# Another order of transfers for a second cross-attention, GpSimd's splits paced by normalisations, and the first batch's probabilities copied earlier

### What does this kernel compute?

```python
def _L1_xattn_ref(hidden_states, encoder_hidden_states, Wq, Wk, Wv, Wo, gq, gk):
    scale = 1.0 / np.sqrt(D)                       # D = 128, H = 16 heads, Skv = 257
    q = (hidden_states @ Wq).reshape(B, Sq, H, D)
    k = (encoder_hidden_states @ Wk).reshape(B, Skv, H, D)
    v = (encoder_hidden_states @ Wv).reshape(B, Skv, H, D)
    q = rmsnorm(q, gq)
    k = rmsnorm(k, gk)
    scores = jnp.einsum('bqhd,bkhd->bhqk', q, k) * scale
    attn = jax.nn.softmax(scores, axis=-1)
    out = jnp.einsum('bhqk,bkhd->bqhd', attn, v)
    return out.reshape(B, Sq, H * D) @ Wo

x = x + _L1_xattn_ref(_layernorm(x), ctx_1024, ...)
x = x + _L1_attn_ref(_layernorm(x), ...)   # block attention with quantised weights, then its feed-forward
x = x + _L1_ffn_ref(_layernorm(x), ...)    # weights from a table of 16 values
```

### Which lines change?

The load of the centred context moves from between the `l1x_rkr` transfers of batches 0 and 1 to before the store of the key norms. The six loads of the block attention's tables move from before the first `l1x_rkr` transfer to behind the third batch's. A pair of GpSimd's pieces waits for both normalisations of its batch, where each piece waited for two more exponentials. ScalarE copies both halves of batch 0's turned probabilities before the exponentials of batch 1, where they came behind the exponentials of batches 1 and (second half) at the start of batch 2's.

```diff
@@ xattn_batches
-    pl.exponentials = sm["exp"]
+    pl.normalised = sm["norm"]
@@ xattn_batches.sync, second cross-attention
-            eng.wait_ge(pl.centred_stored, 16)
             eng.wait_ge(pl.rows_stored, 16 * GQ)
             for b in range(B):
...
                 for a in range(GQ):
                     eng.dma_start(rkr[b % SLOTS][a * S:(a + 1) * S, :, :].rearrange("s g k -> s (g k)"),
...
-                if b == 0:
-                    eng.dma_start(ctxn[:, :, :, :], pl.centred_dram).then_inc(sm["ctx_in"], 16)
+                if b == SLOTS - 1:
+                    meanwhile.load_tables(eng)
+
+    def load_centred(eng):
+        eng.wait_ge(*free)
+        eng.wait_ge(pl.centred_stored, 16)
+        eng.dma_start(ctxn[:, :, :, :], pl.centred_dram).then_inc(sm["ctx_in"], 16)
...
@@ exps, scalar
-            if b >= 2:
+            if b >= 2 and (masked or b > 2):
                 take_pT(b - 2, 1)
...
+            early = not masked and b == 0
+            if early:
+                take_pT(0, 0)
+                take_pT(0, 1)
             if b + 1 < B:
                 exps(b + 1)
...
-            take_pT(b, 0)
+            if not early:
+                take_pT(b, 0)
@@ BlockWeights.sync
+        pl.load_centred(eng)
         self.norms.store(eng)
-        eng.wait_ge(pl.rows_stored, 16 * GQ)
+
+    def load_tables(self, eng):
+        pl, ap = self.pl, self.pl.ap
         for k in ("shift",):
             eng.dma_start(pl.block_tables[k][:, :, :], ap[k]).then_inc(self.s["ahead_in"], 16)
...
@@ BlockWeights.gpsimd
-            eng.wait_ge(pl.exponentials, (n + 1) * B * GQ // self.PIECES)
+            eng.wait_ge(pl.normalised, n // 2 * 2 + 2)
```

More of the change, by code:

```diff
@@ L645, in xattn_batches @@
         pl.centre, pl.store_centred = centre, store_centred
+    else:
+        pl.load_centred = load_centred
     def vector(eng):
```

### What does the profiler show before the change?

How to read it: one execution, slowest core, us unless ns; L and a number is a source line. 1 busy time by engine, 2 the same in 40 slices (tenths; PEclk the granted TensorE clock), 3 DMA queues, 4 the chain that set the end, 5 groups by cost and what they waited for, 6 DMA issues and landing times.

```text
span 451.8 us, 6944 instructions; the slowest of 8 cores (443.8 to 451.8 us)
## 1 busy us (share of the span) xinstructions
PE 379.6 (84%) x2425; PEld 294.1 (65%) x2425; DVE 323.3 (72%) x720; ACT 238.4 (53%) x488; POOL 163.6 (36%) x220
## 2 busy tenths in 40 slices
PE   0499888887889898887796998999996799887687
PEld 0498554455678676665485997997774468565376
DVE  0799899797884989968716666656674986767853
ACT  0596676877866647641603555435543784611432
POOL 1345356845935026970000221302633442401200
PEclk9999999899999999999878999999998999996799
DMA  8993620000040005130007835506039530000000
GB/s 222 360 336 120 213 94 1 0 2 1 0 187 0 0 4 166 46 99 0 1 0 263 330 107 210 187 1 233 5 49 231 147 94 0 1 0 1 1 0 23
DMA packets 8642, 42.20 MB, mean 93 GB/s; under 512 B 2592, under 2 KB 3360, under 8 KB 5664
## 3 DMA queue, kind: packets, MB, share of 16 engines
q1 hardware_dynamic: 8320, 41.50, 28.6%
q10 hardware_dynamic: 288, 0.27, 0.2%
HBM read 40.32 MB, written 1.44 MB: 92 GB/s over the span
## 4 chain that ended last, share of the span: by engine, by line
PE 43%; DVE 29%; ACT 11%; issue 8%; DMA 5%; SPq 2%; POOL 0%; DVEq 0%; ACTq 0%; POOLq 0%
PE ps L196 6%; PE ps L832 5%; PE ps L198 5%; PE ps L197 5%; DVE lu_pair L385 4%; DVE kn_sums L1057 3%; DVE lut_weights L385 2%; PE ps L205 2%; DMA lu_index<-L_idx 2%; PE ps L1382 2%; DMA l1x_rkr<-key_norm_scratch 2%; PE ps L1707 2%; DVE ex_h L1696 2%; ACT lu_pair L361 2%; ACT l1x_prob L750 2%
## 5 line engine op out<-in xcount | busy, mean ns | idle before, releaser
L1057 DVE TENSOR_REDUCE kn_sums<-kn_squares 128x4 f32<-128x512 f32 (+1 forms) x68 | 42.2, 675 | 9.9 <-ACT kn_squares L1049 9.7
L1049 ACT ACTIVATE kn_squares<-ps 128x512 f32<-128x512 f32 (+1 forms) x68 | 40.2, 600 | 17.2 <-PE ps L198 12.2
L172 POOL TENSOR_TENSOR ex_rest<-ex_loaded,ex_head 128x256 fp32r<-128x256 f32 x36 | 27.9, 802 | 41.9 <-ACT ex_head L1552 41.4
L812 PE MATMUL ps<-ctxT,QO 128*128 128x257 f32 x128 | 37.9, 432 | 3.8 <-DVE l1x_mx L657 3.1
L238 POOL TENSOR_TENSOR rstd_all<-veps_all,minus_half 128x1 f32<-128x1 f32 x12 | 7.0, 579 | 70.2 <-DVE veps_all L232 70.0
L812 PEld LDWEIGHTS ps<-ctxT,QO 128*128 128x128 f32 x128 | 24.5, 208 | 11.4 <-DVE l1x_mx L657 4.3
L368 POOL TENSOR_SCALAR lu_pair<-lu_low_bit,lu_difference,lu_table 128x536 f32<-128x536 int32 x18 | 21.0, 1173 | 29.2 <-DVE lu_pair L385 29.2
L196 PE MATMUL ps<-kn_wk_head,kn_ctx_head 128*128 128x512 f32 (+1 forms) x68 | 28.9, 424 | 0.3 <-ACT kn_squares L1049 0.3
L197 PE MATMUL ps<-kn_wk_rest,kn_ctx_head 128*128 128x512 f32 (+1 forms) x68 | 27.6, 406 | 0.0
L198 PE MATMUL ps<-kn_wk_head,kn_ctx_rest 128*128 128x512 f32 (+1 forms) x68 | 27.4, 403 | 0.0
L1156 POOL TENSOR_TENSOR sa_rsin<-sa_qk,sin 128x256 f32<-128x256 f32 (+1 forms) x20 | 14.9, 781 | 32.7 <-ACT sa_qk L1284 32.7
(11 more groups left out here) (333 smaller groups left out, 1098.7 us busy)
## 6 DMA issues: line engine op xcount, KB each, us to landing
ex_loaded<-L_experts SPq DMA_DIRECT2D x8, 1152.0 KB, 6.3
l1x_rkr<-key_norm_scratch SPq DMA_DIRECT2D x32, 128.5 KB, 4.9
sa_wqkv_loaded<-L_wqkvT SPq DMA_DIRECT2D x1, 2560.0 KB, 27.2
s_wo<-L_Wo SPq DMA_DIRECT2D x1, 2048.0 KB, 19.1
sa_wo<-L_woT SPq DMA_DIRECT2D x1, 2048.0 KB, 8.4
lw_wo<-L_Wo SPq DMA_DIRECT2D x1, 2048.0 KB, 17.7
l1q_wq<-L_WqT SPq DMA_DIRECT2D x1, 2048.0 KB, 7.7
s_wqT<-L_WqT SPq DMA_DIRECT2D x1, 1536.0 KB, 13.6
```

Of the source, the lines that this page charges most:

```text
L172: return eng.tensor_tensor(rest.bitcast(F32R), src, head, ALU.subtract)
L812: eng.matmul(ps[:, g, 0:CS], q, ctxT, start=not masked, stop=True).then_inc(sm["scored"], 1)
L1049: eng.activation(self.squares[n % self.RING][0:m, :], self.pl.ps[0:m, self.bank(n), :], ACT.Square).then_inc(s["squared"], 1)
L1057: eng.tensor_reduce(self.sums[0:m, c, a * GQ:(a + 1) * GQ], self.squares[n % self.RING][0:m, :].rearrange("p (h d) -> p h d", h=GQ), AX.X, ...
```

### How fast was the old version?

| | |
|---|---|
| median of 3 runs | 463.74 us (454.28 to 465.58) |
| profiled execution | 453.71 us |
| its span, slowest core (7) | 451.8 us |
| spans of the eight cores | 443.8 to 451.8 us |
| busy share of the span, PE / DVE / ACT / POOL | 84% / 72% / 53% / 36% |
| granted TensorE clock, mean of core 7 | 0.953 |
| `l1x_rkr` transfers | 32 issues of 128.5 KB, median 4.9 us to landing |

### What did the forecast say?

The end was taken as bound by transfers first, then a four-engine loop; gains of about 6.5 us plus 1 us made 7.5 at best, 6.2 kept: 453.7 - 6.2 = 447.5 us, range 442 to 458.

### What happened to the run time?

The edit hardly moved the run time (-0.48%).

| | before | changed |
|---|---|---|
| median, lowest, highest of 16 runs | 463.71, 454.28, 484.29 us | 462.35, 451.50, 487.03 us |
| undisturbed runs, changed / before | | 0.9952 (95% interval 0.9931 to 0.9973) |
| profiled execution | 453.71 us | 451.50 us |
| its span, slowest core | 451.8 us (core 7) | 449.6 us (core 3) |

The kernel became about half a per cent faster, 2.2 us of 454 us, where 6.2 us had been forecast.

What follows compares the result with a forecast made beforehand.

Steps and rivals of the forecast that it cites:

- the order of transfers: Start of the end phase: first maximum about 3 us earlier, batch 1's row already landed for about 1 us more.
- the early copies: Batch 0, ScalarE's copies ahead of the exponentials: the first products start another 1.8 us earlier.
- GpSimd's pacing: GpSimd works beside the maxima, normalisations speed up: some 0.7 us in batch 0, at most 1 us over three batches.
- that worry: Way to about 457 us: queue waits delay the norms' store; ScalarE awaits batch 0's transposes; GpSimd's last pieces enter block attention.
- the 0.35 us allowed for: Batches 0 to 3: faster normalisations give at most 0.35 us a batch before TensorE binds.

### Why was the prediction wrong in size, though the direction was right?

The forecast was a gain of 6.2 us, to 447.5 us; the kernel gained 2.2 us, to 451.5 us. The prediction added up 7.5 us, of which it kept 6.2: 4 us from the order of transfers, 1.8 us from the early copies, and 0.7 us and 1 us from GpSimd's pacing. The copies gave nothing, the pacing about 0.2 us in the stretch where both act, and the transfers about 3 us.

**The main cause of the gain is the order of transfers.** With the order of transfers changed and nothing else, the kernel took 0.9931 (0.9903 to 0.996) of the time before, which of 454 us is 3.1 us (1.8 to 4.4 us); the whole change gave 0.9952 (0.9931 to 0.9973), and each of its other two parts alone 0.9999. The time from the first scores to the first projection was 29.5 to 33.6 us over the eight cores before, and 29.5 us on every core with the order alone.

**What it takes away was read rightly.** The prediction said that the tables' issues and the context kept the first row of norms away, that the first maximum would come 3 us earlier on the profiled core and the next batch's about 1 us more. With the order alone the first maximum came at 0.85 us after the first scores instead of 3.86 us, and the second at 5.8 us instead of 9.9 us, 4.1 us earlier and so 1 us more than the first. It had taken both obstacles out at once without asking whether each was needed; moving the context alone gave 0.9935 (0.9871 to 0.9999), moving the tables alone 0.9934 (0.9895 to 0.9974).

**A small miss: one core's wait was taken for the kernel's.** The page shows the slowest core, and the slowest core of before was the one that waited longest, 3.82 us. Three cores waited 2.4 us or more, four stood at 0.85 us, where the scores let them start, and core 4 came through the stretch in 29.47 us, as fast as any core with the order of transfers alone (29.47 to 29.50 us). Had all eight come through in 29.47 us, the slowest span of that execution would have been core 1's, 451.1 - 3.1 = 448.0 us, so 3.8 us would have been gained of core 7's 4.1 us; this is an estimate from the spans and stretches of that one execution. The forecast of 4 us lies inside the interval that the order alone gave, so this step does not explain the miss. The profiled executions of the two kernels differ by other things too. Term by term, the stretch on the slowest core took 4.14 us less (33.55 to 29.41 us), its first scores came 1.82 us later (340.13 to 341.95 us), and the part behind the projection took 0.12 us more (78.12 to 78.24 us); that is 2.20 us, the difference of the spans (451.8 to 449.6 us). The later start is not the change's doing as far as these runs show: with the pacing or the copies alone, where the transfers stand as before, the last core began at 342.3 and 341.8 us.

**The step that failed: the early copies, forecast at 1.8 us, give nothing.** The prediction let the first products start 1.8 us earlier and took that for a gain of the kernel. They do start earlier, at 8.5 instead of 10.0 us after the first scores. But batch 1's products wait for batch 1's copies, which ScalarE makes behind batch 2's exponentials, and those did not come earlier. With the copies put back in an otherwise changed kernel, batch 1's products came at 15.5 us, with them early at 15.6 us. The time won stood as a longer idle time of TensorE, 2.1 us instead of 0.9 us, and behind it the granted clock fell on five cores of eight (0.66 in the mean of the five microseconds behind it on one of them), which cost each of these 1.0 us up to the projection. With the copies late the clock did not fall there on any core; on one it had fallen a batch earlier, which cost 0.4 us. The mean stretch was 29.3 us with late copies and 30.0 us with early ones.

The prediction had named a way in which the early copies could cost time: ScalarE waits for batch 0's transposes, and batch 1's exponentials come late. It gave this no place in the sum, and it happens. In the changed kernel ScalarE waits 1.60 us there and begins these exponentials at 6.9 us instead of 6.6 us with late copies; with the early copies as the only change one core lost some 0.8 us up to the projection by it. The other part of that worry did not come true: the store of the norms still starts 15.0 us ahead of the first scores.

**Mis-sized: the pacing, forecast at 0.7 us in batch 0 and 1 us over the batches behind it, gives about 0.2 us.** The normalisations did get as fast as forecast. But GpSimd's work has to stand beside something, and now it stands beside the small step that makes the bias of the exponentials, for which ScalarE waits. Groups of instructions from 340 to 374 us, core 7 before the change:

```profile
L686 DVE TENSOR_SCALAR l1x_prob<-l1x_prob,l1x_rinv 128x256 f32<-128x256 f32 x24 | 13.8, 616 | 0.4
L662 DVE SCALAR_TENSOR_TENSOR l1x_nb<-l1x_mx,rq 128x2 f32<-128x2 f32 x12 | 1.9, 160 | 0.4
```

and core 3 after it:

```profile
L692 DVE TENSOR_SCALAR l1x_prob<-l1x_prob,l1x_rinv 128x256 f32<-128x256 f32 x24 | 7.4, 352 | 0.4
L668 DVE SCALAR_TENSOR_TENSOR l1x_nb<-l1x_mx,rq 128x2 f32<-128x2 f32 x14 | 6.2, 439 | 0.5
```

A normalisation went from 616 to 352 ns (6.4 us less in all), the bias step from 160 to 439 ns. GpSimd and VectorE on core 3, a split and the bias step beside it:

```profile
347.75 0.75 POOL L172 TENSOR_TENSOR lf_rest<-lut_weights,lf_head 128x268 fp32r<-128x268 f32 x1
347.85 0.66 DVE L668 SCALAR_TENSOR_TENSOR l1x_nb<-l1x_mx,rq 128x2 f32<-128x2 f32 x1
```

The split ends at 348.50 us and the bias step at 348.51 us, and so it is with the next long ones. The 0.7 us forecast for batch 0 did come (the second maximum at 5.1 us instead of 5.8 us with the order of transfers alone) and was gone a batch later (the third at 10.46 us against 10.52 us). In the steady batches the period went from 4.90 to 4.67 us, 0.23 us and not the 0.35 us allowed for, with no idle time left before the products. Order and pacing together gave a mean stretch of 29.3 us against 29.5 us for the order alone; in the time the two cannot be told apart (0.9933 and 0.9931). With the order of transfers alone, where the pieces stand as before, the bias step still takes 160 ns on average, so it is the pacing that lengthens it; that it is GpSimd's work beside it is read from where the splits stand and end in the trace, and no run took the splits away.

The Trainium skill, "SBUF — State Buffer", section "SBUF: two separate sides", says that VectorE and GpSimd share one pair of ports as an exclusive lock, and that a VectorE operation in a two-port mode, or with two inputs in SBUF while the GpSimd operation reads SBUF, blocks against it. The traces agree for the bias step (two inputs in SBUF, 439 against 160 ns, and ending when the split ends). The normalisation, with one input, is slower beside GpSimd too (616 ns against 352 ns in the mean); which mode it runs in no trace here shows.

**What stays open.** The intervals of the whole change (0.9931 to 0.9973) and of the order alone (0.9903 to 0.996) overlap, so whether the two other parts together cost time is not shown. Up to the projection they do (30.0 against 29.5 us in the mean of eight cores, one execution each), but most of it comes back behind it: from the first scores to the end the mean is 107.7 us with the whole change and 107.6 us with the order alone. On the five cores whose clock fell, the 1.0 us lost at the projection is 0.2 us at the end; why the rest comes back is open. Also open is why only some cores wait for their rows: in the kernel before all eight issue them 6.5 to 7.0 us ahead of the first scores, and three wait.

### What carries over to other kernels?

On several cores, look at the wait on each core before it goes into the sum: a wait that only some cores have is worth, at most, the distance to the slowest core that would be left without it (here 3.8 of 4.1 us), and a transfer that lands just in time on half of them is a sign that its issue needs a few microseconds of lead, not that everything ahead of it must go. Work brought forward by one batch pays only if the next batch's copy of it can follow; otherwise it moves the idle time, and a longer idle time can be followed by a lower clock of TensorE. Follow a loss in one stretch to the end of the kernel before counting it: of 1.0 us here 0.2 us was left. When two engines disturb each other, moving the one moves the disturbance: ask which instruction it will then stand beside, and who waits for that.

### What did the runs show of the hardware?

- An idle time of TensorE of 2.1 us before batch 1's products was followed by a lower granted clock on five of eight cores, one of 1.8 to 1.9 us at the same place (early copies alone) on one of five, and one of 0.93 us (late copies) on none of seven. One of 1.29 us before batch 0's products was followed by it on one of eight cores with late copies and on none of eight with the order of transfers alone. The same program showed both outcomes on cores whose times up to the idle time agreed within 0.04 us. A fall behind the 2.1 us cost 1.0 us at the projection and 0.2 us at the end of the span.
- A VectorE instruction on 128x2 elements took 160 ns by itself and up to 662 ns while GpSimd was splitting, so that a step of a few columns lost more beside GpSimd than its own length; it ended within 0.03 us of the end of the split beside it.
- Four row transfers of 128.5 KB, issued 9.3 to 9.7 us ahead of the first scores with 1 MB right behind them, landed in time on all eight cores; issued 6.5 to 7.0 us ahead in the same company they left three cores of eight waiting 2.4 to 3.8 us.
